# Minimum of two limits by a two-input instruction instead of a reduction, with one column copy less

## The chip, the cores and the metric

The kernel runs on one core of a Trainium2 chip. Time is device microseconds of that core. Its engines are TensorE (PE in the profile), VectorE (DVE), ScalarE (ACT), GpSimd (POOL) and SyncE (SP), which issues the DMAs. Each runs its own queue of instructions in order and waits on semaphores for the others.

## The reference

The input is 4 x 1024 tokens of width 128, 4096 tokens in all. A layer of sliding-window attention with a feed-forward block comes first, then a product-key memory layer, and the changed part is in the latter. Cut to what matters:

```python
sim = jnp.einsum('pbnhd,hkpd->pbnhk', q, keys)          # 2 x tokens x 8 heads x 32 keys
sx, ix = jax.lax.top_k(sim[0], TOPK)                     # TOPK = 8
sy, iy = jax.lax.top_k(sim[1], TOPK)
all_scores = (sx[..., :, None] + sy[..., None, :]).reshape(b, n, H, TOPK * TOPK)
scores, pk = jax.lax.top_k(all_scores, TOPK)
h = gelu_new(jnp.einsum('bnd,bnhkd->bnhk', x, down_embed[indices]))
h = jax.nn.softmax(scores, axis=-1) * h
out = jnp.einsum('bnhk,bnhkd->bnd', h, up_embed[indices])
```

Per token and head, the 8 best pairs of an x key and a y key are wanted, out of 32 x 32.

## The kernel before

The program has stages. Attention runs over 32 tiles of 128 tokens until about 285 us, feed-forward and layer norms over 8 groups of 512 tokens until about 400 us, a short stage prepares the keys' weights, and from 428 us on the product-key stage runs over the 32 tiles. Only this last stage is changed.

The kernel gathers nothing. It computes all 1024 experts of a token and gates them by a matrix of weights that is nonzero for the chosen pairs. That matrix is a sum of TERMS = 4 products of a left mask over x keys and a right mask over y keys, and the masks come from comparing similarities with four limits each. These lie in the SBUF tile `limits`, one per parity of the tile's number (`limits0`, `limits1`): columns 0 to 3 serve the left masks, 3 to 6 the right ones. With all scores taken relative to the best of their side, column 2 holds the second-best x score, 4 the second-best y score, 6 the threshold theta (a little under the eighth-best pair sum), 5 is theta minus column 2. Columns 0 and 1 are minima: of theta and column 2, and of theta minus column 4 and column 2. Column 3 stays zero.

Engines share the work of a tile t, and the loops `d_dve`, `d_pool`, `d_pe`, `d_act`, `d_dma` run through `over_tiles`: three iterations written out at the start, a hardware loop, three written out at the end, with two tiles to an iteration. Each engine works on several tiles at once, in the order in which the loop body is written.

- VectorE (`d_dve`), in this order: `top_keys(t+1)` (L1226, 16 top-8 searches in PSUM, and L1230, which subtracts the best), `last_moments(t-2)` (L1286 to L1292), `turn_right(t)` (L1266), `top_pairs(t+1)` (L1237, 8 searches in `cand`), `gate(t-1)` (L1281, twice), `edges(t+1)` (L1242, the changed one), `normaliser(t+1)` (L1248, L1251), `masks(t+1)` (L1257 right, L1260 left), `turn_left(t)` (L1272).
- GpSimd (`d_pool`): `scale_right(t)` (L553, L557), `tops(t+1)` (L520 to L531, with the changed copies), `classes(t)` (L564), `thresholds(t+1)` (L540, L544, changed), `scale_left(t)` (L571), `last_scale(t-2)` (L578, L581).
- TensorE (`d_pe`): `up_projection(t-1)` (L823, L827), `similarities(t+2)` (L791), `down(t+1)` (L815), `outer(t)` (L806, 256 small matmuls, whose result the gate takes).

The waits around the change: L540 waits for the last search of `top_pairs`; `edges` waits for L544 (`limits_done`); the left mask L1260 waits for `edges` (`edges_done`). L553 waits for the reciprocal L1251, L557 for the right mask L1257. L571 waits only for GpSimd's own L564. The gate waits for `outer`, `top_keys` for `similarities`.

Of the kernel before, what the change touches and what calls it, by code (L numbers as in the profile page):

```python
# [19 lines left out]
ALU = mybir.AluOpType  # L20
ACT = mybir.ActivationFunctionType
AX_X = mybir.AxisListType.X
# [4 lines left out]
P = 128  # L27
# [9 lines left out]
PK_HEADS = 8  # L37
# [16 lines left out]
def attention_and_product_keys(nc, x, x_wrapped, ln1_g, ln1_b, ln2_g, ln2_b, w1, b1, w2, b2, w_q, w_qT,  # L54
# [7 lines left out]
    with ExitStack() as ctx:  # L62
        def sb(name, shape, dt=F32):
            return ctx.enter_context(nc.sbuf_tensor(name, shape, dt))

        def sem(name):
            return ctx.enter_context(nc.semaphore(name))

        def two(name, shape, dt=F32):
            return [sb(f"{name}{p}", shape, dt) for p in range(2)]  # L70
# [96 lines left out]
        top_rel = sb("top_rel", [P, PH, TOPK])  # L167
# [4 lines left out]
        z = sb("z", [P, PK_HEADS])  # L172
        rz = two("rz", [P, PK_HEADS])

        limits = two("limits", [P, PK_HEADS, 10])
        rel_exp = two("rel_exp", [P, PH, KEYS])

        def halves(flat):
# [96 lines left out]
        edges_done = sem("edges_done")  # L275
# [21 lines left out]
        def need(eng, s, n):  # L297

            if not isinstance(n, int) or n > 0:
                eng.wait_ge(s, n)  # L300

        def hold(eng):

            eng.sem_inc(seq, 1)
# [8 lines left out]
        def bcast(ap, dim, n):  # L313

            wide = ap.unsqueeze(dim)
            return wide.broadcast_to([n if d == dim else size for d, size in enumerate(wide.shape)])

        def stretch(ap, n):

            return ap.broadcast_to(list(ap.shape[:-1]) + [n])  # L320
# [101 lines left out]
        def _(pool):  # L422
# [93 lines left out]
            def tops(t, p):  # L516

                pool.wait_ge(top_done, t + 1)
                hold(pool)
                nc.gpsimd.tensor_tensor(top_rel[:], top[p][:], stretch(top[p][:, :, 0:1], TOPK), ALU.subtract  # L520
                                        ).then_inc(top_step, 1)
                pool.wait_ge(top_step, t + 1)
                need(pool, best_done, t)
                hold(pool)
                xs, ys = top_rel[:, 0:PK_HEADS, :], top_rel[:, PK_HEADS:PH, :]
                nc.gpsimd.tensor_copy(limits[p][:, :, 2:5:2].rearrange("p h a -> p a h"),
                                      top_rel[:, :, 1].rearrange("p (a h) -> p a h", a=2))
                nc.gpsimd.tensor_copy(limits[p][:, :, 7:10:2], stretch(top_rel[:, 0:PK_HEADS, 1:2], 2))
                nc.gpsimd.tensor_tensor(cand[:, :, 0:16].rearrange("p h (a b) -> p h a b", a=2),
                                        bcast(xs[:, :, 0:2], 3, TOPK), bcast(ys, 2, 2), ALU.add)  # L530
                nc.gpsimd.tensor_tensor(cand[:, :, 16:CANDS].rearrange("p h (a b) -> p h a b", b=2),  # L531
                                        bcast(xs[:, :, 2:TOPK], 3, 2), bcast(ys[:, :, 0:2], 2, TOPK - 2), ALU.add
                                        ).then_inc(cand_ready, 1)

            def thresholds(t, p):

                pool.wait_ge(best_done, t + 1)
                hold(pool)
                theta = limits[p][:, :, 6:7]
                nc.gpsimd.tensor_scalar(theta, best[p][:, :, TOPK - 1:TOPK], 1.0 + SLACK, -SLACK, ALU.mult, ALU.add  # L540
                                        ).then_inc(theta_done, 1)
                pool.wait_ge(theta_done, t + 1)
                hold(pool)
                nc.gpsimd.tensor_tensor(limits[p][:, :, 5:9:3], stretch(theta, 2), limits[p][:, :, 2:5:2], ALU.subtract  # L544
                                        ).then_inc(limits_done, 1)

            def scale_right(t, p):
# [35 lines left out]
            def d_pool(i):  # L583
                for p in range(2):
                    t, o = 2 * i + p, 1 - p
                    if have(t):
                        scale_right(t, p)
                    if have(t + 1):
                        tops(t + 1, o)
                    if have(t):  # L590
                        classes(t, p)
                    if have(t + 1):
                        thresholds(t + 1, o)
                    if have(t):
                        scale_left(t, p)
                    if have(t - 2):
                        last_scale(t - 2)
# [372 lines left out]
        def _(v):  # L970
            V = nc.vector
# [267 lines left out]

            def edges(t, p):  # L1240
                v.wait_ge(limits_done, t + 1)
                V.tensor_reduce(limits[p][:, :, 0:2], limits[p][:, :, 6:10].rearrange("p h (a e) -> p h a e", e=2), AX_X,  # L1242
                                ALU.min).then_inc(edges_done, 1)

            def normaliser(t, p):

# [49 lines left out]
            def d_dve(i):  # L1296
                for p in range(2):
                    t, o = 2 * i + p, 1 - p
                    if have(t + 1):
                        top_keys(t + 1, o)  # L1300
                    if have(t - 2):
                        last_moments(t - 2, p)
                    if have(t):
                        turn_right(t, p, i)
                    if have(t + 1):
                        top_pairs(t + 1, o)
                    if have(t - 1):
                        gate(t - 1, o)
                    if have(t + 1):
                        edges(t + 1, o)  # L1310
                        normaliser(t + 1, o)
                        masks(t + 1, o)
                    if have(t):
                        turn_left(t, p)
# [34 lines left out]
```

## Time and profile before

| | us |
|---|---|
| median of 3 runs | 786.37 (785.28 to 787.84) |
| the profiled execution, its own time | 785.28 |
| its span in the trace | 783.4 |
| PE busy | 624.2 (80%) |
| PEld busy | 517.8 (66%) |
| DVE busy | 617.0 (79%) |
| ACT busy | 334.5 (43%) |
| POOL busy | 435.2 (56%) |
| busy time of L1242, the changed reduction | 5.7 (32 instructions) |
| busy time of L528, the removed copy | 6.7 (32 instructions) |

Busy shares are means over stages that have different limits. The product-key stage has to be read by itself: start times and durations of single instructions on the engines that stand in a chain there, and the idle time ahead of them, which the trace puts down to what ended it.

### The profile page before, as it was taken

The numbers are of one execution on the slowest core, as the hardware profiler recorded it, in microseconds if no ns is written. First come the engines' busy times: TensorE is split into PE (matmuls) and PEld (weight loads), VectorE is DVE, ScalarE is ACT, GpSimd is POOL, SyncE is SP. The second block draws the span as 40 slices with busy tenths as digits, with TensorE's granted clock in tenths as the row PEclk, the third lists the DMA queues.
The fourth block names the chain that finished last, engine by engine and source line by source line (L and its number), as shares of the span: only waits on it lengthen the run. The fifth ranks groups of instructions, "written<-read, shape, count | busy, mean of one in ns | idle before, by whom it ended". The sixth has DMA issues, their size and how long they took to land.

```text
span 783.4 us, 46593 instructions
## 1 busy us (share of the span) xinstructions
PE 624.2 (80%) x19753; PEld 517.8 (66%) x19783; DVE 617.0 (79%) x1903; ACT 334.5 (43%) x514; POOL 435.2 (56%) x672
## 2 busy tenths in 40 slices
PE   5889989999988977877847487787877777777775
PEld 4667768778876855554645376676766666666674
DVE  3656747776766757999965888899999999999982
ACT  3434534545444452433320434455555455455540
POOL 4222422333232423554521778879888888898881
PEclk9999999999999998988975789999999999999997
DMA  6511111111111110000000122312222222222221
GB/s 171 196 32 38 30 29 30 37 33 35 33 36 28 34 54 14 15 28 13 0 8 3 40 62 64 70 41 67 67 67 67 64 64 67 67 67 51 58 61 41
DMA packets 45361, 38.81 MB, mean 50 GB/s; under 512 B 6512, under 2 KB 40432, under 8 KB 45040
## 3 DMA queue, kind: packets, MB, share of 16 engines
q1 hardware_dynamic: 45296, 37.86, 19.1%
q8 instruction: 51, 0.84, 0.4%
q14 instruction: 14, 0.11, 0.0%
HBM read 16.86 MB, written 2.10 MB: 24 GB/s over the span
## 4 chain that ended last, share of the span: by engine, by line
PE 41%; DVE 39%; issue 16%; POOL 1%; DVEq 1%; ACT 1%; DMA 1%; another core or an unknown queue 1%; SPq 0%; POOLq 0%; ACTq 0%
PE ps L640 12%; PE ps L653 8%; DVE top L1226 5%; PE ps L666 5%; DVE wq_sb L1257 4%; DVE prod L1281 3%; PE ps L635 3%; PE ps L806 3%; PE ps L827 3%; DVE hidT L1272 3%; DVE best L1237 2%; DVE stats L1040 2%; DVE x L1057 2%; DVE r_x L1266 2%; DVE r L1057 2%
## 5 line engine op out<-in xcount | busy, mean ns | idle before, releaser
L999 DVE TENSOR_REDUCE row_max<-ps 128x8 f32<-128x768 f32 x64 | 61.3, 958 | 77.2 <-PE ps L640 77.2
L827 PE MATMUL ps<-up_sb,prod 128*128 128x128 f32 x512 | 81.4, 322 | 46.7 <-DVE prod L1281 46.3
L462 POOL COPY v_ones<-v_raw 96x512 f32<-96x512 f32 x32 | 19.5, 609 | 168.5 <-DMA v_raw<-in_x_wrapped 168.5
L827 PEld LDWEIGHTS ps<-up_sb,prod 128*128 128x128 f32 x512 | 75.0, 229 | 53.4 <-DVE prod L1281 53.2
L864 ACT ACTIVATE arena<-arena 128x768 f32<-128x768 f32 x64 | 54.0, 844 | 125.9 <-DVE arena L1002 125.9
L640 PE MATMUL ps<-early 128*32 128x96 f32 x4096 | 102.4, 250 | 6.3 <-issue 6.3
L640 PEld LDWEIGHTS ps<-early 128*32 128x32 f32 x4096 | 86.8, 111 | 29.1 <-issue 29.1
L806 PE MATMUL ps<-arena,hidT 128*32 128x32 f32 x8192 | 82.0, 200 | 25.5 <-issue 20.8
L806 PEld LDWEIGHTS ps<-arena,hidT 128*32 128x32 f32 x8192 | 76.9, 112 | 31.0 <-issue 22.2
L557 POOL TENSOR_TENSOR wq_sb<-wq_sb,rel_exp 128x1024 f32<-128x1024 f32 x32 | 76.2, 2380 | 8.2 <-POOL rel_exp L553 7.2
L653 PE MATMUL ps<-ident,arena 128*96 128x128 f32 x512 | 70.0, 280 | 12.9 <-issue 7.6
L848 ACT ACTIVATE arena<-ps 96x512 f32<-96x512 f32 x128 | 68.6, 585 | 26.1 <-PE ps L653 26.1
L815 PEld LDWEIGHTS ps<-xT,downT_sb 128*128 128x128 f32 x512 | 63.4, 195 | 12.1 <-issue 11.1
L653 PEld LDWEIGHTS ps<-ident,arena 128*96 128x96 f32 x512 | 52.8, 127 | 24.2 <-issue 13.8
L950 ACT ACTIVATE out_tile<-ps,shift,rstd 128x128 f32<-128x128 f32 x32 | 14.7, 458 | 120.0 <-POOL shift L581 120.0
L1002 DVE TENSOR_TENSOR arena<-ps,row_max 128x768 f32<-128x768 f32 x64 | 61.3, 957 | 5.1 <-DVE row_max L999 0.2
L815 PE MATMUL ps<-xT,downT_sb 128*128 (+1 forms) x512 | 63.3, 277 | 1.5
L571 POOL TENSOR_TENSOR wqT_sb<-wqT_sb,rel_exp 128x768 f32<-128x768 f32 x32 | 63.9, 1997 | 0.4 <-issue 0.2
L1226 DVE MAX8 top<-ps 128x8 f32<-128x32 f32 x512 | 52.5, 174 | 10.2 <-remote 7.5
L457 POOL TENSOR_SCALAR early<-own_x,head_in_group 128x128 f32<-128x128 f32 x128 | 56.8, 463 | 6.6 <-POOL own_x L452 6.5
L473 POOL TENSOR_TENSOR rstd<-var_eps,minus_half 128x4 f32<-128x4 f32 (+1 forms) x18 | 22.0, 1224 | 63.6 <-DVE var_eps L1051 50.2
L666 PE MATMUL ps<-v_ones,arena 96*32 96x9 f32 x4096 | 48.4, 179 | 5.0 <-issue 5.0
(138 smaller groups left out, 1275.4 us busy)
## 6 DMA issues: line engine op xcount, KB each, us to landing
arena<-r_x SPq DMA_DIRECT2D x128, 128.0 KB, 2.4
v_raw<-in_x_wrapped SPq DMA_DIRECT2D x128, 48.0 KB, 1.8
arena<-in_x SPq DMA_DIRECT2D x8, 256.0 KB, 5.1
x_tile<-in_x SPq DMA_DIRECT2D x32, 64.0 KB, 1.8
x<-in_x SPq DMA_DIRECT2D x8, 256.0 KB, 2.8
xT_tile<-xT SPq DMA_DIRECT2D x32, 64.0 KB, 1.9
out<-out_tile SPq DMA_DIRECT2D x32, 64.0 KB, 1.5
wq_sb<-in_w_q SPq DMA_DIRECT2D x1, 1024.0 KB, 9.6
```

The source lines that it names most:

```text
L557: nc.gpsimd.tensor_tensor(right[p], right[p], bcast(ey.rearrange("p h j -> p j h"), 3, TERMS), ALU.mult).then_inc(right_ready, 1)
L571: nc.gpsimd.tensor_tensor(left[p][:, :, :, 0:TERMS - 1], left[p][:, :, :, 0:TERMS - 1], bcast(ex, 3, TERMS - 1), ALU.mult).then_inc(left_r ...
L640: mm = nc.tensor.matmul(ps[32 * h:32 * h + 32, g, b * WIN:(b + 1) * WIN], queries[p][:, b, h], windows[p][:, g, b * W:b * W + WIN], start= ...
L653: mm = nc.tensor.transpose(ps[0:WIN, 4 + g % 2, b * P:(b + 1) * P], probs[p][:, g * BLOCKS + b, :], ident[:])
L666: mm = nc.tensor.matmul(ps[32 * h:32 * h + 32, 6 + half, k * VW:(k + 1) * VW], probsT[g][:, b, 32 * h:32 * h + 32], v_ones[p][:, b, 4 * g ...
L806: mm = nc.tensor.matmul(slots[32 * g:32 * g + 32, k, c], leftT[p][:, r // 2, r % 2, :], blocks_of[p][:, :, r // 2, r % 2, GROUP * g:GROUP ...
L815: mm = nc.tensor.matmul(ps[:, 4 + half, (c % 4) * P:(c % 4 + 1) * P], downT_sb[:, c * P:(c + 1) * P], xT[:, tok(t)].rearrange("p (q r k) - ...
L827: mm = nc.tensor.matmul(ps[:, 6 + p, 0:P], pairs[:, c // 2, c % 2], up_sb[:, c, :], start=False, stop=(c == EC - 1))
L848: return nc.scalar.activation(out_ap, in_ap, ACT.Copy)
L999: V.tensor_reduce(mx.rearrange("p (a b) -> p a b", a=2), sc, AX_X, ALU.max).then_inc(max_done, 1)
L1002: V.tensor_tensor(shifted[p][:, at:at + 8, :].rearrange("p (a b) c -> p a b c", a=2), sc, bcast(mx.rearrange("p (a b) -> p a b", a=2), 3, ...
L1226: last = V.max(top[p][:, k, :], ps[:, p, k * KEYS:(k + 1) * KEYS])
```

## The change

The minimum for columns 0 and 1 was a reduction over pairs of columns, (6, 7) and (8, 9), for which GpSimd had copied column 2 into 7 and 9. Now theta minus column 4 is written into column 7 instead of 8, so that the two values to be compared stand side by side in columns 6 and 7, and one TENSOR_TENSOR of VectorE takes the minimum of these and column 2, which is broadcast. The copy on GpSimd falls away and the tile has 8 columns instead of 10. All values are the same.

```diff
-        limits = two("limits", [P, PK_HEADS, 10])
+        limits = two("limits", [P, PK_HEADS, 8])
...
                 nc.gpsimd.tensor_copy(limits[p][:, :, 2:5:2].rearrange("p h a -> p a h"),
                                       top_rel[:, :, 1].rearrange("p (a h) -> p a h", a=2))
-                nc.gpsimd.tensor_copy(limits[p][:, :, 7:10:2], stretch(top_rel[:, 0:PK_HEADS, 1:2], 2))
...
-                nc.gpsimd.tensor_tensor(limits[p][:, :, 5:9:3], stretch(theta, 2), limits[p][:, :, 2:5:2], ALU.subtract
+                nc.gpsimd.tensor_tensor(limits[p][:, :, 5:8:2], stretch(theta, 2), limits[p][:, :, 2:5:2], ALU.subtract
                                         ).then_inc(limits_done, 1)
...
             def edges(t, p):
                 v.wait_ge(limits_done, t + 1)
-                V.tensor_reduce(limits[p][:, :, 0:2], limits[p][:, :, 6:10].rearrange("p h (a e) -> p h a e", e=2), AX_X,
-                                ALU.min).then_inc(edges_done, 1)
+                V.tensor_tensor(limits[p][:, :, 0:2], limits[p][:, :, 6:8], stretch(limits[p][:, :, 2:3], 2), ALU.min
+                                ).then_inc(edges_done, 1)
```

One line is gone, so names of lines behind L528 are one lower in the changed kernel (L1242 becomes L1241, L571 becomes L570).

VectorE's queue around `edges`, in the product-key stage, before. `limits1` and `best1` are the tiles of one parity, `prod` is where the gate writes.

```order
L1237 MAX best1<-cand 128x8 x8
L1281 TENSOR_TENSOR prod<-ps,early 128x4x128 x2
L1242 TENSOR_REDUCE limits1<-limits1 128x8x2
L1248 TENSOR_REDUCE z<-best_exp1 128x8
L1251 RECIPROCAL rz1<-z 128x8
L1257 TENSOR_TENSOR wq_sb<-ps,limits1 128x1024
```

The same place in the changed kernel:

```order
L1236 MAX best1<-cand 128x8 x8
L1280 TENSOR_TENSOR prod<-ps,early 128x4x128 x2
L1241 TENSOR_TENSOR limits1<-limits1 128x8x2
L1247 TENSOR_REDUCE z<-best_exp1 128x8
L1250 RECIPROCAL rz1<-z 128x8
```

The place in the queue is the same; the kind of the instruction is another.

GpSimd's queue over the same tile, before: `top_rel` holds the scores relative to the best, `wqT_sb` is where the left masks lie.

```order
L520 TENSOR_TENSOR top_rel<-top0 128x128
L526 COPY limits0<-top_rel 128x2x8
L528 COPY limits0<-top_rel 128x8x2
L529 TENSOR_TENSOR cand<-top_rel 128x8x16
L531 TENSOR_TENSOR cand<-top_rel 128x8x12
L564 TENSOR_TENSOR wqT_sb<-wqT_sb 128x256x3
L540 TENSOR_SCALAR limits0<-best0 128x8
L544 TENSOR_TENSOR limits0<-limits0 128x8x2
L571 TENSOR_TENSOR wqT_sb<-wqT_sb,rel_exp1 128x256x3
```

And in the changed kernel:

```order
L520 TENSOR_TENSOR top_rel<-top0 128x128
L526 COPY limits0<-top_rel 128x2x8
L528 TENSOR_TENSOR cand<-top_rel 128x8x16
L530 TENSOR_TENSOR cand<-top_rel 128x8x12
L563 TENSOR_TENSOR wqT_sb<-wqT_sb 128x256x3
L539 TENSOR_SCALAR limits0<-best0 128x8
L543 TENSOR_TENSOR limits0<-limits0 128x8x2
L570 TENSOR_TENSOR wqT_sb<-wqT_sb,rel_exp1 128x256x3
```

One copy is gone and all else follows in the old order.

## Rows read from the trace of the kernel before

**Rows 1.** The page, busy tenths of the span in 40 slices of 19.6 us.

```profile
DVE  3656747776766757999965888899999999999982
...
POOL 4222422333232423554521778879888888898881
```

**Rows 2.** Timeline, DVE, 631 to 652: start, duration (us), line, tiles, idle before.

```profile
631.74 0.17 DVE L1242 TENSOR_REDUCE limits<-limits 128x16 f32<-128x32 f32 x1
...
640.55 1.27 DVE L1281 TENSOR_TENSOR prod<-ps,early 128x512 f32<-128x512 f32 x2
641.74 0.18 DVE L1242 TENSOR_REDUCE limits<-limits 128x16 f32<-128x32 f32 x1
641.83 0.22 DVE L1248 TENSOR_REDUCE z<-best_exp 128x8 f32<-128x64 f32 x1
642.08 0.20 DVE L1251 RECIPROCAL rz<-z 128x8 f32<-128x8 f32 x1
642.20 1.24 DVE L1257 TENSOR_TENSOR wq_sb<-ps,limits 128x1024 f32<-128x1024 f32 x1
...
651.84 0.18 DVE L1242 TENSOR_REDUCE limits<-limits 128x16 f32<-128x32 f32 x1
```

**Rows 3.** Timeline, POOL, the same tile, 640.7 to 646.5.

```profile
640.83 0.21 POOL L540 TENSOR_SCALAR limits<-best 128x8 f32<-128x8 f32 x1 [0.18 <-DVE best L1237]
641.23 0.23 POOL L544 TENSOR_TENSOR limits<-limits 128x16 f32<-128x16 f32 x1 [0.18 <-POOL limits L540]
641.41 2.00 POOL L571 TENSOR_TENSOR wqT_sb<-wqT_sb,rel_exp 128x768 f32<-128x768 f32 x1
...
644.56 0.62 POOL L553 TENSOR_TENSOR rel_exp<-rel_exp,rz 128x256 f32<-128x256 f32 x1 [0.17 <-issue]
645.44 2.40 POOL L557 TENSOR_TENSOR wq_sb<-wq_sb,rel_exp 128x1024 f32<-128x1024 f32 x1 [0.26 <-POOL rel_exp L553]
```

**Rows 4.** Timeline, layer-norm stage, 305.1 to 307.6, DVE and POOL.

```profile
305.24 1.71 POOL L488 TENSOR_TENSOR x_b<-r_x,b_all 128x512 f32<-128x512 f32 x1
...
305.87 1.64 DVE L1072 TENSOR_TENSOR r_x<-y,ln_b_all 128x512 f32<-128x512 f32 x1
...
306.91 1.72 POOL L481 TENSOR_TENSOR x_lnb<-x,ln_b_all 128x512 f32<-128x512 f32 x1
...
307.43 1.28 DVE L1057 TENSOR_SCALAR r<-r,moments,rstd 128x128 f32<-128x128 f32 x1
```

**Rows 5.** Timeline, DVE at 285.2, and all eight of that line: ns minimum, median, maximum.

```profile
285.33 0.69 DVE L1072 TENSOR_TENSOR r_x<-y,ln_b_all 128x512 f32<-128x512 f32 x1
...
L1072 DVE TENSOR_TENSOR r_x<-y,ln_b_all x8: 691/1638/1646, 285.3 to 372.9; 128x512 f32<-128x512 f32 x8
```

**Rows 6.** Groups by line and shape: busy us, mean ns of one, idle before.

```profile
L528 POOL COPY limits<-top_rel 128x16 f32<-128x16 f32 x32 | 6.7, 209 | 0.0
...
L1186 DVE TENSOR_TENSOR q_shift<-q_mean,q_scale 128x9 f32<-128x9 f32 x1 | 0.2, 170 | 0.0
```

**Rows 7.** Timeline, DVE and POOL, the stage's second tile, 424 to 460.

```profile
441.35 0.19 DVE L1242 TENSOR_REDUCE limits<-limits 128x16 f32<-128x32 f32 x1 [1.21 <-POOL limits L544]
...
441.52 1.99 POOL L571 TENSOR_TENSOR wqT_sb<-wqT_sb,rel_exp 128x768 f32<-128x768 f32 x1 [0.21 <-issue]
```

**Rows 8.** Waits of DVE, 441.3 to 755.3: us in total, times, longest.

```profile
DVE top L1226 <- remote: 7.5, 9, 1.2
...
DVE prod L1281 <- PE ps L806: 4.2, 6, 1.4
```

**Rows 9.** Timeline, PE; then windows: busy us by engine, PEclk, DMA, GB/s.

```profile
462.90 3.19 PE L827 MATMUL ps<-up_sb,prod 128*128 128x128 f32 x16 [0.36 <-DVE prod L1281]
...
641.88 2.15 PE L827 MATMUL ps<-up_sb,prod 128*128 128x128 f32 x16 [2.22 <-DVE prod L1281]
...
463.70:467.00 3.30, 3.30 (x14) 2.67 (x13) 3.03 (x3) 0.46 (x1) 2.89 (x4) 0.50 0.02 3
620.00:640.00 20.00, 15.53 (x584) 13.67 (x586) 19.39 (x75) 10.42 (x14) 17.75 (x27) 1.00 0.29 66
```

## The prediction, written before the changed kernel was run

> **What bounds the kernel now.** I read the page first, for the shape of the whole span. The changed lines run only from 430 us to the end, in the stage that handles the 32 tiles of 128 tokens, and there VectorE's tenths are 8 and 9 and GpSimd's 7 to 9, the fullest rows of the page there [rows 1]. Both are near their limit, so the next view is the timeline of one quiet tile on each of the two engines [rows 2, 3].
>
> On VectorE the instructions follow one another without a recorded wait for another engine: `edges` (L1242) starts at 641.74, then the sum z, the reciprocal, the two masks, the transposes, the top-8 searches, the gate, and `edges` again at 651.84. The three `edges` shown are 10.00 and 10.10 us apart [rows 2]; I use 10.05. GpSimd in the same stretch is also nearly gapless: L540 at 640.83, L544 at 641.23, L571 from 641.41 for 2.00 us, then L578, L581, L553 at 644.56 and L557 at 645.44 [rows 3]. GpSimd does wait for VectorE (0.18 us ahead of L540), while VectorE waits for nothing of GpSimd. So VectorE sets the 10.05 us and GpSimd follows with hardly anything to spare.
>
> Besides this there are VectorE waits on TensorE in this stage, between the second tile and the last: 7.5 us in 9 waits ahead of L1226 (the longest 1.2; the row names no engine, but TensorE's similarities for that tile come last there) and 4.2 us in 6 waits ahead of the gate L1281 (the longest 1.4) [rows 8].
>
> **Part 1, one GpSimd copy less per tile (old L528).** 32 copies of 209 ns, 6.7 us of GpSimd time [rows 6]; GpSimd's next instruction starts some 0.05 us before the one ahead has ended (L571 at 641.41, L544 until 641.46 [rows 3]), so each gives back about 0.16 us. In the quiet tiles this shortens nothing, as VectorE doesn't wait for GpSimd. It counts where VectorE does wait, at the stage's start, where nothing else is in flight yet: the second `edges` waited 1.21 us for L544 [rows 7], and the first likewise, less long. One copy stands in each of those two chains, so the gain is 2 x 0.16 = 0.3 us in all. The memset of limits gets 64 columns instead of 80; it lies at the very start beside the first loads, and I cost it at nothing.
>
> **Part 2, the subtraction L544.** Same size, another column stride. Nothing, unless the stride matters, for which no row speaks.
>
> **Part 3, `edges` itself.** By its size alone this is a tie. The reduce reads 32 elements in 0.18 us and the next instruction starts 0.09 us after it [rows 2]. The new instruction writes the same 16 elements; the nearest row is a TENSOR_TENSOR of 9 elements at 170 ns [rows 6]. So between 0.02 us less and 0.02 us more per tile, within 0.6 us over 32. I take zero.
>
> But it is a different kind of instruction: a TENSOR_TENSOR whose two inputs both lie in SBUF. All other TENSOR_TENSORs of VectorE in this stage have one input in PSUM (the gate, the masks, L1230). The trace has two-SBUF-input ones in an earlier stage, and there I looked for what they do beside GpSimd. L1072, 128x512, takes 0.69 us at 285.33 with GpSimd idle [rows 5]. The same line at 305.87 takes 1.64 us. GpSimd's L488, which reads SBUF, had begun at 305.24 and ended at 305.24 + 1.71 = 306.95; L1072 ended at 307.51, 0.56 us later [rows 4]. Its 512 elements take (691 - 170) / 503 = 1.04 ns each, an estimate from [rows 5, 6], so 0.53 us. It did almost nothing until L488 was through and then ran its whole body. GpSimd's next one, L481, started on time but took 1.72 us. Whoever is first keeps the other out.
>
> The Trainium skill, page "SBUF — State Buffer", section "Who interferes with whom", says the same in general: a VectorE instruction with two SBUF inputs contends with a GpSimd instruction that reads SBUF, the later one blocks fully, and tensor_reduce does not contend on trn2. By that rule alone the edit would turn an immune instruction into an exposed one; it speaks against the change, and the rows above agree with it.
>
> Who is first here? L571 starts 0.18 us after L544, out of GpSimd's own queue, at 641.41; `edges` waits for L544 too but starts only after the gate, at 641.74 [rows 2, 3]. L571 reads SBUF and runs until 641.41 + 2.00 = 643.41. The new `edges` would end 16 x 1.04 ns plus some 0.02 us later, at 643.44. After the blocked L1072 the next instruction started 0.08 us before its end (307.43 against 307.51) [rows 4]. So L1248 would start at 643.36 instead of 641.83: **1.53 us later, per tile**. Everything behind it on VectorE is in the same queue: z, the reciprocal, both masks, both transposes, the next top-8 searches.
>
> Which tiles? In tile 0 there is no L571 yet. In tile 1 `edges` starts at 441.35 and L571 only at 441.52 [rows 7], so VectorE is first. The other 30 have L571 ahead: 30 x 1.53 = 45.9 us.
>
> **Does the delay stay?** GpSimd could take it up only if its chain moved with it. L553 needs the reciprocal, which would end at 643.81 and is used at 644.56; L557 needs the right mask, which would end at 642.20 + 1.24 + 1.53 = 644.97 and is used at 645.44 [rows 2, 3]. So GpSimd is not late, L571 isn't either, and GpSimd waits longer for the next top-8. The next L540 again follows VectorE's last search by about 0.2 us and L571 comes 0.33 us ahead of `edges`, so the collision repeats. The period becomes 10.05 + 1.53 = 11.58 us.
>
> What it takes up is TensorE's lateness. Its waits ahead of L1226 and L1281, 7.5 + 4.2 = 11.7 us, are each no longer than 1.4 us [rows 8], and VectorE would arrive 1.53 us later in both places. I take all of it as absorbed, with none of it as the other end.
>
> **The sum**, against the profiled run (785.28 us, span 783.4, thus 1.9 outside): + 45.9 - 11.7 - 0.3 = + 33.9, thus 819.2. The median of the runs shown is 1.1 above the profiled one, thus 820.3; I say **820.5**.
>
> **Rivals.**
> *A, no collision.* The small `edges` has its operands before it can be kept out, or L571 isn't first. For: no two-input instruction this small meets GpSimd in the trace. Against: the eight L1072 have a median of 1638 ns and a maximum of 1646 [rows 5], so that the collision came wherever L488 ran and always at full length. L571 would have to start 0.33 us later, the point from which it decides. Then 0.3 us are gained, give or take 0.6: 786.1, no change. A gain over 0.3% (2.4 us) would need a mechanism that I don't see.
> *B, the waits are not absorbed.* TensorE idles 2.22 us ahead of L827 in a quiet tile, where its granted clock is 1.00, the 2.4 GHz level, and would now idle some 3.7. In a tile where the clock was 0.5 for a while, the 1.2 GHz level, L827 took 3.19 us instead of 2.15 [rows 9]. If the longer idling brings more such falls, new waits replace the old: + 45.9 - 0.3, thus 832.
> *C, TensorE becomes the bound.* With the lower clock all along, its 15.53 / 2 = 7.8 us of matmuls per tile grow by 3.19 / 2.15 to 11.5 [rows 9], and with the 1.27 us of the gate, which it must let pass between `outer` and L827 [rows 2], the period is 12.8. That is 30 x (12.8 - 11.58) = 37 us above the forecast, thus 857; with half the tiles in it 839. Against: with 2.22 us idle in every tile the clock stays at 1.00 over the 20 us shown.
> *D, the interface is shared, not held.* Then `edges` takes perhaps 0.1 us more, 3 us in all: 789. [Rows 4] speak against it: L1072 would have shown progress during L488.
>
> **How the numbers follow.** My forecast with most of the waits absorbed 0.72; B 0.10; C 0.06; A 0.08; D 0.04. The range reaches from 812 (a delay of 1.25 us per tile, 30 x 1.25 - 11.7 = + 26) to 833 (B), and leaves out A, D, C and a little of the forecast. Within 0.3% is about what a measurement of this kernel can tell from no change: A gives 0.07 for that and 0.01 for faster; all else is slower.
>
> **What would show it.** In the changed kernel's trace: the new L1241 at 1.7 us instead of 0.18, ending within 0.05 us of the end of L570 (the old L571), in tiles 2 to 31 but not in 0 and 1; starts of L1241 11.6 us apart; GpSimd's idle time ahead of L520 up by over a microsecond a tile; waits ahead of L1225 and L1280 near zero outside the last 28 us. If L1241 stays at 0.17 to 0.18, A holds and I am wrong by 34 us. If L1241 is long but the period exceeds 12, look at the granted clock (B, C).

## The result, and the profile after

| | before | changed |
|---|---|---|
| median of 4 runs, us | 787.11 (785.28 to 790.84) | 817.06 (812.53 to 819.17) |
| span of the profiled execution, us | 783.4 | 815.7 |

The ratio is 1.040, with a 95% interval of 1.036 to 1.043: the kernel became 30 us slower. The forecast was 820.5 with a range of 812 to 833.

The page of the changed kernel, busy tenths and granted clock in 40 slices of 20.4 us, to be held against [rows 1]:

```profile
DVE  3556757777756849999767999899999999999992
...
POOL 4122323332333216454316777777778777877782
PEclk9999999999999999898667799899899999899998
```

In the product-key stage VectorE is at 9 nearly everywhere and GpSimd has come down from 8 and 9 to 7 and 8. VectorE is thus the bound alone, and GpSimd waits for it. The timeline of VectorE in a quiet tile, as [rows 2] showed it before:

```profile
638.94 1.70 DVE L1241 TENSOR_TENSOR limits<-limits 128x16 f32<-128x16 f32 x1
...
650.49 1.70 DVE L1241 TENSOR_TENSOR limits<-limits 128x16 f32<-128x16 f32 x1
652.11 0.21 DVE L1247 TENSOR_REDUCE z<-best_exp 128x8 f32<-128x64 f32 x1
...
652.47 1.17 DVE L1256 TENSOR_TENSOR wq_sb<-ps,limits 128x1024 f32<-128x1024 f32 x1
```

And that of GpSimd, which answers to [rows 3]:

```profile
646.11 0.40 POOL L520 TENSOR_TENSOR top_rel<-top 128x128 f32<-128x128 f32 x1 [1.10 <-DVE top L1225]
...
649.59 0.21 POOL L539 TENSOR_SCALAR limits<-best 128x8 f32<-128x8 f32 x1 [0.56 <-DVE best L1236]
649.99 0.22 POOL L543 TENSOR_TENSOR limits<-limits 128x16 f32<-128x16 f32 x1 [0.18 <-POOL limits L539]
650.16 1.99 POOL L570 TENSOR_TENSOR wqT_sb<-wqT_sb,rel_exp 128x768 f32<-128x768 f32 x1
652.11 0.55 POOL L577 TENSOR_TENSOR rstd<-var,minus_half 128x1 f32<-128x1 f32 x1
```

An instruction on 16 elements lasts 1.70 us. It starts 0.33 us behind the start of `scale_left` (L570), which ends at 650.16 + 1.99 = 652.15, and itself ends at 650.49 + 1.70 = 652.19. GpSimd, with nothing to make up for, waits 1.10 us for the top-8 searches and 0.56 for the pairs. The two `edges` are 11.55 us apart; in the quiet tiles it is 11.44 and 11.55 in turn, where it was 10.00 and 10.10.

All 32 of that line, by duration in ns (minimum, median, maximum):

```profile
L1241 DVE TENSOR_TENSOR limits<-limits x32: 175/1691/1948, 434.6 to 788.5; 128x16 f32<-128x16 f32 x32
```

The groups of this stage, with busy us and mean ns, for `edges` and the right mask (1236 ns before):

```profile
L1241 DVE TENSOR_TENSOR limits<-limits 128x16 f32<-128x16 f32 x32 | 49.7, 1554 | 2.1 <-POOL limits L543 2.1
...
L1256 DVE TENSOR_TENSOR wq_sb<-ps,limits 128x1024 f32<-128x1024 f32 x32 | 37.5, 1173 | 0.0
```

The minimum, 175 ns, is tile 0, where no `scale_left` runs yet. Tile 1 is the maximum, and the forecast had it wrong. The timeline there, DVE and POOL:

```profile
442.64 1.99 POOL L570 TENSOR_TENSOR wqT_sb<-wqT_sb,rel_exp 128x768 f32<-128x768 f32 x1
442.72 1.95 DVE L1241 TENSOR_TENSOR limits<-limits 128x16 f32<-128x16 f32 x1 [1.21 <-POOL limits L543]
```

Before, L571 came 0.17 us behind `edges` in this tile, after 0.21 us in which GpSimd had waited for nothing that the profile shows [rows 7]. That pause is gone, and 0.08 us are enough to lose.

VectorE's waits from the second tile to the last (us, times, longest), against [rows 8]:

```profile
DVE prod L1280 <- PE ps L805: 3.0, 5, 1.1
...
DVE top L1225 <- PE ps L791: 1.1, 1, 1.1
```

That is 4.1 us instead of 11.7. Nearly all that went are waits ahead of the top-8 searches, 7.5 us before and 1.1 now; those ahead of the gate came down from 4.2 to 3.0 only. All but 0.2 us of what stayed lies before 518 us.

The sum of the difference then reads: L1241 is busy 49.7 us instead of 5.7, thus + 44.0; the waits on TensorE - 7.6; the right mask 32 x 0.063 = - 2.0 (below); the copy - 0.3 as forecast, which no row shows by itself. Together + 34.1, where the spans differ by 32.3. Two things stand outside these terms. The first `edges` comes at 434.6 instead of 433.0, so 1.6 us are of the stages ahead, which the change doesn't touch. And in the last 28 us VectorE's waits on TensorE fell by 1.1 and one on GpSimd by 1.1. Some 1.2 us are left over, less than runs of one kernel differ by.

### The profile page after: what moved, and what is told of

It is laid out like the page before. It is cut to its first block, busy times and chain, and to the rows that moved or that the text cites. A ratio compares the mean times of both kernels' runs of the same rounds, so it can differ in the third digit from the quotient of the medians.

```text
span 815.7 us, 46591 instructions
## 1 busy us (share of the span) xinstructions
PE 639.0 (78%) x19783; PEld 526.7 (65%) x19783; DVE 657.5 (81%) x1903; ACT 334.4 (41%) x514; POOL 429.6 (53%) x640
## 4 chain that ended last, share of the span: by engine, by line
DVE 42%; PE 38%; issue 15%; POOL 1%; DVEq 1%; DMA 1%; ACT 1%; SPq 0%; POOLq 0%; ACTq 0%
PE ps L639 12%; PE ps L652 8%; DVE limits L1241 5%; DVE top L1225 5%; PE ps L665 5%; DVE hidT L1271 3%; DVE prod L1280 3%; PE ps L634 3%; DVE wqT_sb L1259 3%; PE ps L826 3%; PE ps L805 3%; DVE best L1236 2%; DVE wq_sb L1256 2%; DVE stats L1039 2%; DVE x L1056 2%
## 5 line engine op out<-in xcount | busy, mean ns | idle before, releaser
L826 PE MATMUL ps<-up_sb,prod 128*128 128x128 f32 x512 | 87.3, 339 | 58.1 <-DVE prod L1280 57.5
L826 PEld LDWEIGHTS ps<-up_sb,prod 128*128 128x128 f32 x512 | 79.9, 242 | 64.6 <-DVE prod L1280 64.0
L639 PE MATMUL ps<-early 128*32 128x96 f32 x4096 | 104.5, 254 | 6.7 <-issue 6.7
L805 PE MATMUL ps<-arena,hidT 128*32 128x32 f32 x8192 | 82.1, 200 | 33.9 <-issue 21.4
L639 PEld LDWEIGHTS ps<-early 128*32 128x32 f32 x4096 | 89.0, 113 | 29.9 <-issue 29.9
L570 POOL TENSOR_TENSOR wqT_sb<-wqT_sb,rel_exp 128x768 f32<-128x768 f32 x32 | 63.8, 1994 | 0.2 <-POOL wqT_sb L563 0.2
```

Source lines behind the costliest of these rows:

```text
L570: nc.gpsimd.tensor_tensor(left[p][:, :, :, 0:TERMS - 1], left[p][:, :, :, 0:TERMS - 1], bcast(ex, 3, TERMS - 1), ALU.mult).then_inc(left_r ...
L639: mm = nc.tensor.matmul(ps[32 * h:32 * h + 32, g, b * WIN:(b + 1) * WIN], queries[p][:, b, h], windows[p][:, g, b * W:b * W + WIN], start= ...
L805: mm = nc.tensor.matmul(slots[32 * g:32 * g + 32, k, c], leftT[p][:, r // 2, r % 2, :], blocks_of[p][:, :, r // 2, r % 2, GROUP * g:GROUP ...
L826: mm = nc.tensor.matmul(ps[:, 6 + p, 0:P], pairs[:, c // 2, c % 2], up_sb[:, c, :], start=False, stop=(c == EC - 1))
```

## The experiments

Their times are compared with runs of the kernel before on the same chip, whose median was 785.58 us for the two-input minimum alone, the two halves, `last_scale` and the plain delay; 788.52 for the memset and half the delay; 787.7 for the sixteen columns and the saving without the collision.

**One part alone: the two-input minimum on the old columns**

```diff
-                V.tensor_reduce(limits[p][:, :, 0:2], limits[p][:, :, 6:10].rearrange("p h (a e) -> p h a e", e=2), AX_X,
-                                ALU.min).then_inc(edges_done, 1)
+                V.tensor_tensor(limits[p][:, :, 0:2], limits[p][:, :, 6:9:2], stretch(limits[p][:, :, 2:3], 2), ALU.min
+                                ).then_inc(edges_done, 1)
```

> The kernel before, with one part of the change alone: edges is the two-input minimum, on the old 10 columns, with the copy still made (though nobody reads it). Theory (the instruction with two SBUF inputs is kept out while GpSimd's scale_left runs): edges lasts 1.69 us in tiles 1 to 31 and ends 0.03 us after scale_left, as in the changed kernel (median 1691 ns); the time is that of the changed kernel, 817, or up to 2 us more, since the right mask, which took 1.17 us there and 1.24 before, may go with the old columns: 816 to 821. Rival (what costs is the missing copy or the new stride of the columns): edges 0.18 us and 785 to 789.

Measured: 817.01 us (ratio 1.042, 1.036 to 1.047), with the copy and the old columns in place. The kind of the instruction carries the whole loss. The durations of `edges` here:

```profile
L1242 DVE TENSOR_TENSOR limits<-limits x32: 175/1692/1704, 432.7 to 786.2; 128x16 f32<-128x16 f32 x32
```

Tile 1 of this kernel, from the timeline, went the other way than in the changed one:

```profile
441.04 0.17 DVE L1242 TENSOR_TENSOR limits<-limits 128x16 f32<-128x16 f32 x1 [1.21 <-POOL limits L544]
...
441.21 1.99 POOL L571 TENSOR_TENSOR wqT_sb<-wqT_sb,rel_exp 128x768 f32<-128x768 f32 x1 [0.21 <-issue]
```

Same instruction, same place in the program, same neighbour on GpSimd: where `edges` starts 0.17 us first it lasts 0.17 us, where `scale_left` starts 0.08 us first, as in the changed kernel, it lasts 1.95. My expectation said tiles 1 to 31; it was 2 to 31. (In tile 1 of every kernel here without the copy `scale_left` is first by 0.08 us, save the one with the memset ahead of it; in every one with the copy it is second by 0.17. Why the copy shifts this is not shown.)

**`scale_left` in two halves**

```diff
-                nc.gpsimd.tensor_tensor(left[p][:, :, :, 0:TERMS - 1], left[p][:, :, :, 0:TERMS - 1],
-                                        bcast(ex, 3, TERMS - 1), ALU.mult).then_inc(left_ready, 1)
+                for part in range(2):
+                    keys = slice(16 * part, 16 * part + 16)
+                    last = nc.gpsimd.tensor_tensor(left[p][:, keys, :, 0:TERMS - 1], left[p][:, keys, :, 0:TERMS - 1],
+                                                   bcast(ex[:, keys], 3, TERMS - 1), ALU.mult)
+                last.then_inc(left_ready, 1)
```

> The changed kernel with scale_left split into two GpSimd instructions over 16 keys each; all else as it is. Theory (the interface is held for one instruction, and given to the waiting one at its end): the first half runs from 0.33 us ahead of edges for about 1.03 us, so edges lasts 0.73 us (0.68 to 0.80) instead of 1.69 and ends 0.03 us after the first half; period 11.5 - 0.95 = 10.55; 30 x 0.95 = 28 us less, of which some 4 come back as VectorE is on time for TensorE's lateness again: 792 (789 to 797). Rival (VectorE waits until GpSimd's work on those tiles is done, or the interface is shared): no gain, 816 to 820, since the second half follows without a gap.

Measured: 803.22 us (ratio 1.023, 1.020 to 1.027). The timeline of one tile, both engines:

```profile
632.20 2.13 POOL L572 TENSOR_TENSOR wqT_sb<-wqT_sb,rel_exp 128x384 f32<-128x384 f32 x2
...
632.54 0.78 DVE L1244 TENSOR_TENSOR limits<-limits 128x16 f32<-128x16 f32 x1
...
643.18 0.78 DVE L1244 TENSOR_TENSOR limits<-limits 128x16 f32<-128x16 f32 x1
```

All halves, by duration:

```profile
L572 POOL TENSOR_TENSOR wqT_sb<-wqT_sb,rel_exp x64: 1084/1088/1095, 441.0 to 781.8; 128x384 f32<-128x384 f32 x64
```

The wait is halved as expected: 0.78 us. The first half ends at 632.20 + 1.09 = 633.29 and `edges` at 633.32. So the hold ends with the one instruction, though the next is queued right behind it. The period of 10.64 us fits too. The time does not: 803 and not 792. The waits of VectorE in the same stretch, to 755 us, tell where the rest is:

```profile
DVE top L1228 <- remote: 8.7, 11, 1.7
...
DVE prod L1283 <- PE ps L808: 3.7, 5, 1.0
```

12.4 us of waits. I had allowed for some 4 us to come back on top of the changed kernel's 4.1, and 8.3 did, so that they are as long as before the change. `edges` is busy 24.8 us in all, 24.9 less than in the changed kernel, where I had reckoned with 28. That makes 16.6 us less; the medians differ by 13.8, and the rest isn't traced. The experiment with half the delay takes the waits up.

**`last_scale` ahead of `scale_left`**

```diff
-                    if have(t):
-                        scale_left(t, p)
                     if have(t - 2):
                         last_scale(t - 2)
+                    if have(t):
+                        scale_left(t, p)
```

> The changed kernel with GpSimd's last_scale (the 0.55 us power and the small scale behind it) put ahead of scale_left; all else as it is. Theory: what stands in the queue behind the subtraction decides the wait. The power starts 0.33 us ahead of edges and ends 0.22 behind its start, so edges lasts 0.25 us (0.2 to 0.3). scale_left begins about 1 us later than before and ends just where turn_left would start, for 0 to 0.1 us per tile. Period 10.1 to 10.2, time 787 (785 to 791). Rival (edges waits for scale_left in particular, by data or a semaphore): edges would last 2.7 us and the time be over 840.

Measured: 790.36 us (ratio 1.005, 1.001 to 1.008): most of the loss is gone by the order of two GpSimd steps. One tile, from its timeline:

```profile
632.64 0.55 POOL L577 TENSOR_TENSOR rstd<-var,minus_half 128x1 f32<-128x1 f32 x1
632.97 0.17 DVE L1241 TENSOR_TENSOR limits<-limits 128x16 f32<-128x16 f32 x1
...
633.62 1.99 POOL L570 TENSOR_TENSOR wqT_sb<-wqT_sb,rel_exp 128x768 f32<-128x768 f32 x1
```

The rival is out: `edges` doesn't wait for `scale_left` in particular. My number for the remaining wait missed. The power L577 still ran for 0.22 us when `edges` began, and `edges` took 0.17 us all the same, not 0.25; so it was in 25 tiles. L577 reads one element per partition, so its reading may have been over by then; nothing here shows it. All of `edges` in this kernel:

```profile
L1241 DVE TENSOR_TENSOR limits<-limits x32: 156/171/1954, 430.7 to 759.0; 128x16 f32<-128x16 f32 x32
```

The maximum shows what I had not foreseen: in five tiles (1, 2, 5, 6 and 30) `scale_left` was under way all the same when `edges` came, and `edges` took 1.5 to 1.95 us. The order of the queue removes the collision in most tiles, not in all.

**A GpSimd instruction that only writes, in between**

```diff
+        filler = sb("filler", [P, 1152])
...
                 pool.wait_ge(classes_done, t + 1)
                 hold(pool)
+                nc.gpsimd.memset(filler[:], 0.0)
```

> The changed kernel with a GpSimd memset of 1152 columns (some 1.15 us, it writes SBUF and reads nothing) put between the subtraction and scale_left; all else as it is. It asks what it is of GpSimd's instruction that keeps edges out. Theory (its reading): edges starts while the memset runs and lasts 0.17 to 0.18 us; the small loss goes, but GpSimd's queue gets 1.1 us longer per tile and becomes the bound: period 10.9 to 11.1, time 808 to 815. Rival (any GpSimd instruction that uses SBUF): edges ends 0.03 us after the memset, so it lasts 0.8 to 1.2 us.

Measured: 808.95 us in one run. One tile, from its timeline:

```profile
644.21 1.06 POOL L570 MEMSET filler<- 128x1152 f32 x1
644.30 0.17 DVE L1243 TENSOR_TENSOR limits<-limits 128x16 f32<-128x16 f32 x1
...
645.22 1.99 POOL L572 TENSOR_TENSOR wqT_sb<-wqT_sb,rel_exp 128x768 f32<-128x768 f32 x1
```

And all of `edges` here:

```profile
L1243 DVE TENSOR_TENSOR limits<-limits x32: 166/173/1920, 438.0 to 778.7; 128x16 f32<-128x16 f32 x32
```

`edges` starts 0.09 us into a memset of 1.06 us and lasts 0.17. (The maximum is one early tile, in which `scale_left` was 0.10 us ahead of it.) So what kept it out elsewhere is GpSimd's reading, not its use of SBUF as such. The time lies in the range, but only in part for the reason that I gave. In most tiles without a wait on TensorE the period is 10.7 to 10.9 us, and VectorE now waits for GpSimd there, 0.2 to 0.3 us at a time; I had said 10.9 to 11.1. The rest is waits on TensorE ahead of the top-8 searches, which I had left out; in all tiles together they are:

```profile
DVE top L1227 <- PE ps L793: 15.3, 15, 2.0
```

The Trainium skill, page "SBUF — State Buffer", section "Who interferes with whom", says that a VectorE instruction with two SBUF inputs contends with a GpSimd instruction that reads SBUF and not with one that only writes it, and that the port pair they share is an exclusive lock. These runs agree: 1.70 us behind a reader of 1.99 us, 0.78 us behind one of 1.09, 0.17 us beside a memset of 1.06. The power L577 doesn't fit: it reads SBUF and was still running, and `edges` took 0.17 us beside it. There the measurement decides.

**The delay without the collision**

```diff
+        idle_sum = sb("idle_sum", [P, 1])
...
             def edges(t, p):
...
+                if not isinstance(t, int) or t > 0:
+                    V.tensor_reduce(idle_sum[:], kept[:, 0:1408], AX_X, ALU.max)
```

> The kernel before with a reduction of 1408 elements with one SBUF input added behind edges on VectorE, in tiles 1 to 31, its result unused: some 1.53 us of VectorE time with no collision. It measures the price of the delay by itself. Theory (the changed kernel lost only VectorE's delay, less the waits on TensorE that it swallows): the new reduction's successor starts 1.53 us later, period 11.58, waits on TensorE ahead of the top-8 searches and the gate fall from 11.7 to some 4 us, time 819 (816 to 822), that is the changed kernel's 817 plus 2 for the right mask. Rival B of the prediction (waits aren't swallowed): 830 or more. Rival (the collision also cost something beside the delay): clearly under 815.

Measured: 817.32 us (ratio 1.043, 1.039 to 1.046). The added reduction and its successor:

```profile
635.45 0.17 DVE L1243 TENSOR_REDUCE limits<-limits 128x16 f32<-128x32 f32 x1
635.54 1.61 DVE L1246 TENSOR_REDUCE idle_sum<-kept 128x1 f32<-128x1408 f32 x1
637.07 0.21 DVE L1251 TENSOR_REDUCE z<-best_exp 128x8 f32<-128x64 f32 x1
```

1.53 us of ordinary work in the same place costs what the collision costs, to within the 2 or 3 us by which runs of one kernel differ. (The terms are not the same one by one: 31 x 1.53 = 47.4 us here against 44.0 there, and the right mask without its gain of 2.0, but 2.0 us less of waits.) So there is no sign that the changed kernel lost anything beside the delay, and rival B (832) is out. In the waits of VectorE from the second tile to the last only one group on TensorE is left:

```profile
DVE prod L1284 <- PE ps L807: 2.1, 4, 0.7
```

**Half the delay**

```diff
+                    V.tensor_reduce(idle_sum[:], kept[:, 0:608], AX_X, ALU.max)
```

> The kernel before with a one-input reduction of 608 elements behind edges, some 0.69 us of plain VectorE time per tile with no collision. The kernel with scale_left halved had a wait of 0.70 us, a period of 10.6 as foretold, but a time of 803 instead of 792. Theory (what it lost beyond the delay is TensorE's: with a longer period its clock falls more often, and a delay this short doesn't cover the waits that follow): the same here without any collision, period 10.75 in quiet tiles, waits on TensorE ahead of the top-8 searches 8 to 9 us again, time 805 (802 to 808), 2 us more than there for the right mask. Rival (halving scale_left cost something of its own): 795 or less.

Measured: 807.53 us (ratio 1.024, 1.019 to 1.030), against 803.22 with `scale_left` halved, whose ratio is the same. So there is no sign that the split cost that kernel anything of its own. The windows view of 480 to 700 us shows TensorE's part. After the stretch and its length come busy us and instructions of PE, PEld, DVE, ACT and POOL, and then the granted clock. The kernel before:

```profile
480.00:700.00 220.00, 172.51 (x6352) 152.23 (x6375) 207.52 (x793) 112.89 (x151) 189.56 (x277) 0.97 0.28 64
```

The same stretch with half the delay:

```profile
480.00:700.00 220.00, 171.39 (x5852) 147.98 (x5850) 207.58 (x755) 103.61 (x140) 177.29 (x258) 0.92 0.25 58
```

With the full delay:

```profile
480.00:700.00 220.00, 166.13 (x5620) 144.89 (x5629) 213.56 (x720) 100.72 (x137) 170.75 (x247) 0.91 0.25 57
```

And of the changed kernel:

```profile
480.00:700.00 220.00, 165.52 (x5572) 142.82 (x5571) 212.02 (x705) 98.91 (x135) 168.32 (x230) 0.93 0.25 57
```

The mean granted clock is 0.91 to 0.93 in the three with a longer period and 0.97 before: the 1.2 GHz level is granted more often. The same view from one `edges` to the next shows what that does. Two tiles in a row of the kernel before, of which the first has a wait of 0.90 us ahead of L1226:

```profile
549.29:560.29 11.00, 9.05 (x292) 8.15 (x293) 9.81 (x39) 5.20 (x7) 8.98 (x14) 0.86 0.27 61
560.29:570.40 10.11, 7.80 (x292) 6.84 (x293) 9.79 (x39) 5.20 (x7) 9.01 (x14) 1.00 0.28 64
```

With half the delay, where the first has a wait of 0.45 us:

```profile
544.80:556.16 11.36, 9.41 (x293) 8.22 (x293) 10.59 (x40) 5.21 (x7) 9.04 (x14) 0.85 0.25 57
556.16:566.85 10.69, 7.78 (x293) 6.83 (x293) 10.40 (x40) 5.20 (x7) 9.00 (x14) 1.00 0.28 64
```

In the changed kernel, where neither has one:

```profile
547.00:558.56 11.56, 9.42 (x293) 8.21 (x293) 11.24 (x39) 5.21 (x7) 8.89 (x13) 0.85 0.24 56
558.56:569.99 11.43, 7.86 (x293) 6.84 (x293) 11.14 (x38) 5.16 (x7) 8.82 (x13) 1.00 0.26 59
```

In the tiles shown with the lower clock TensorE is busy for 9.1 to 9.4 us instead of 7.8. Of the 21 tiles from the ninth to the 29th, 4 are such in the kernel before, and those 4 are the ones with a wait ahead of the top-8 searches. With half the delay they are 10, and again just those 10 have a wait. With the full delay they are 12 and in the changed kernel 10, and none has one. That the clock falls more often because TensorE idles longer per tile is a supposition; what makes it fall wasn't tried. VectorE's waits ahead of its top-8 searches, with half the delay (I had said 8 to 9 us):

```profile
DVE top L1227 <- PE ps L793: 6.0, 11, 1.6
```

With 1.5 us more slack they go nearly all; with 0.7 us most remain, though the delay is added in full. So half of the delay costs 2.4% and the whole 4.3%; in proportion it would be 1.9%, which is just at the lower end of the interval, so that the traces carry this point more than the times do.

**Sixteen columns**

```diff
-        limits = two("limits", [P, PK_HEADS, 10])
+        limits = two("limits", [P, PK_HEADS, 16])
```

> The kernel before with 16 columns per head in limits instead of 10, nothing else: 64 bytes from head to head instead of 40. In the changed kernel the right mask took 1.17 us (1170 to 1179 ns) in every tile, tile 0 included, instead of 1.22 to 1.25. Theory (the distance from head to head sets it: at 40 bytes the four limits of some heads lie across a boundary of 32 bytes, at 32 or 64 bytes none do): 1.17 us here too, 0.065 us less per tile, 32 x 0.065 = 2 us, time 784.5 against 786.5. Rival (the mask ran faster because VectorE came later relative to GpSimd): 1.24 us and no difference.

Measured: 786.23 us (ratio 0.999, 0.996 to 1.002). The mask's durations are what was expected, in all tiles:

```profile
L1257 DVE TENSOR_TENSOR wq_sb<-ps,limits x32: 1169/1172/1174, 438.6 to 761.8; 128x1024 f32<-128x1024 f32 x32
```

So the distance between heads in `limits` sets it: 1.236 us at 40 bytes, 1.173 at 32 (changed kernel), 1.172 at 64; with the two-input minimum on the old columns, 40 bytes again, it was 1.230. Whether it is a boundary of 32 bytes, as I supposed, wasn't tried; the left mask, which reads four limits too, changed by a few ns only. The 2 us don't show in a total that scatters by more than that.

**The saving without the collision**

```diff
-        limits = two("limits", [P, PK_HEADS, 10])
+        limits = two("limits", [P, PK_HEADS, 16])
...
-                nc.gpsimd.tensor_copy(limits[p][:, :, 2:5:2].rearrange("p h a -> p a h"),
-                                      top_rel[:, :, 1].rearrange("p (a h) -> p a h", a=2))
-                nc.gpsimd.tensor_copy(limits[p][:, :, 7:10:2], stretch(top_rel[:, 0:PK_HEADS, 1:2], 2))
+                both = limits[p][:].rearrange("p h (k c) -> p h k c", k=2)
+                nc.gpsimd.tensor_copy(both[:, :, :, 2:5:2].rearrange("p h k a -> p a h k"),
+                                      bcast(top_rel[:, :, 1].rearrange("p (a h) -> p a h", a=2), 3, 2))
...
-                nc.gpsimd.tensor_tensor(limits[p][:, :, 5:9:3], stretch(theta, 2), limits[p][:, :, 2:5:2], ALU.subtract
+                nc.gpsimd.tensor_tensor(limits[p][:, :, 5:15:9], stretch(theta, 2), limits[p][:, :, 2:5:2], ALU.subtract
...
-                V.tensor_reduce(limits[p][:, :, 0:2], limits[p][:, :, 6:10].rearrange("p h (a e) -> p h a e", e=2), AX_X,
+                V.tensor_reduce(limits[p][:, :, 0:2], limits[p][:].rearrange("p h (a c) -> p h a c", a=2)[:, :, :, 2:7:4], AX_X,
```

> A version meant to be better than both: the change's saving without its collision. limits has 16 columns; one GpSimd copy writes the second-best scores twice (columns 2, 4 and 10, 12), the subtraction writes 5 and 14, and edges is a reduction over columns (2, 6) and (10, 14), so that the second copy falls away and VectorE's instruction has one input. Theory: edges 0.18 us; 0.3 us at the stage's start for the copy, and 2 us for the right mask if the theory of the 16 columns holds: 784 against 786.5. If the right mask stays at 1.24 us: 786.2, no difference that can be measured.

Measured: 786.89 us (ratio 0.999, 0.996 to 1.001). `edges` as a reduction with longer steps takes 0.20 us, and is not kept out:

```profile
L1242 DVE TENSOR_REDUCE limits<-limits x32: 189/196/209, 437.8 to 757.2; 128x16 f32<-128x32 f32 x32
```

The copy was free where it stood, as far as the times can tell: without it the kernel is neither faster nor slower beyond the interval.

## Why the prediction held, point by point

**The bound.** VectorE in the product-key stage; shown by the plain delay, which costs 32 us without touching anything else.

**The copy, the subtraction, the smaller tile.** Forecast at 0.3 us together. The run without the copy and with a one-input reduction doesn't contradict it, but its interval of 0.3% is 2 us wide to either side and can't show 0.3. What I missed is the tile's width: the right mask became 0.063 us faster per tile, 2.0 us in all, for which I had no term.

**The collision, 30 x 1.53.** The term was the right one and came to + 44.0 instead of + 45.9. In quiet tiles `edges` lasts 1.68 to 1.70 us, as reckoned, and ends 0.02 to 0.04 us after `scale_left`. The period is 11.50 us on the mean instead of 11.58, mostly by the faster right mask. The tiles differ from the forecast in two ways. Tile 1 was hit too, + 1.8, as GpSimd's pause of 0.21 us fell away. And in five tiles (2, 4, 5, 7 and 30), where the gate had waited for TensorE, `scale_left` was further on when `edges` came, so that the wait was shorter; that is most of the remaining 3.7 us. The rule read off an instruction of 512 elements in another stage, its body of 0.53 us run whole after the neighbour's end, carried over to one of 16 elements.

**The delay stays; GpSimd doesn't carry it on.** Right: GpSimd's wait ahead of L520 is 1.10 us in the tile shown, and L539 follows VectorE.

**The absorbed waits, 11.7.** 7.6 us went and 4.1 stayed. The step that missed is that VectorE "would arrive 1.53 us later in both places". Ahead of the top-8 searches that held (7.5 us became 1.1). Ahead of the gate it gained little (4.2 became 3.0). The gate waits for `outer`, which itself starts behind VectorE's `turn_left`, so that a delay ahead of both moves both. In the tiles where the gate still waited, TensorE stopped inside `outer` and waited for nothing that the profile shows, before as after. One such tile before and in the changed kernel:

```profile
473.60 0.62 PE L806 MATMUL ps<-arena,hidT 128*32 128x32 f32 x39 [2.08 <-issue]
...
476.75 0.56 PE L805 MATMUL ps<-arena,hidT 128*32 128x32 f32 x39 [2.60 <-issue]
```

What causes these stops stays open. Of rival B the first half came true and the second didn't: the clock did fall more often (0.93 instead of 0.97), but no new wait came of it with the full delay, only with half of it.

**The rivals.** A (no collision, 786) and D (shared, 789) are out by the 1.69 us that `edges` lasts. B was 832 and C 839 to 857; the period never passed 11.6 us in quiet tiles.

**The sum.** Terms forecast: + 45.9 - 11.7 - 0.3 = + 33.9. Measured: + 44.0 - 7.6 - 2.0 - 0.3 = + 34.1 by terms and + 32.3 by the spans. Two misses, 4.1 us too much taken as absorbed and 3.9 us too much charged for the collision and the mask, cancelled each other; that the sum fits to a fraction of a microsecond is luck.

## What to carry to other kernels

Before an instruction on VectorE is swapped for a cheaper-looking one, count its inputs in SBUF and see what GpSimd is doing at that moment: with two of them, and a large GpSimd instruction that reads SBUF already running, it waited until that instruction had ended, with 16 elements as with 512. Who is first is decided by tenths of a microsecond, so look at the queue behind the semaphore that releases it. Two ways out stood the test here: a step that doesn't keep it out put next in that queue, if it is there anyway (`last_scale`, 790 us; with a memset added for the purpose it was 809), and a form with one input in SBUF (the reduction; and the right mask, with its other input in PSUM, ran beside `scale_left` in its usual 1.24 us [rows 2, 3]). And a saving on an engine that only follows another was worth nothing that could be measured, however full its row is.

## What the runs showed that I had not expected

- A mask of 1024 elements that reads four limits per head took 1.24 us with heads 40 bytes apart and 1.17 us at 32 or 64 bytes. The cause was not settled.
- A GpSimd power on one element, running for 0.55 us, kept nothing out 0.33 us after its start, while a multiplication of 768 elements did to its end.
- Time added to the engine that is the bound isn't linear in the total: 0.7 us per tile cost 2.4%, 1.5 us cost 4.3%, as the longer delay also covers TensorE's lateness and the shorter one mostly doesn't.
- TensorE's granted clock fell in 4 of 21 tiles before and in 10 of the same 21 in the changed kernel, where it cost nothing, as VectorE came later than TensorE in any case.
